# Latent attention: the rotary swap moved from DMAs to a VectorE shuffle, and two load signals in place of one

**Profiler page.** One profiled execution on the slowest core, in us unless ns is written; L12 is line 12 of the kernel. 1 busy time (PEld: TensorE's weight loads), 2 busy tenths in 40 slices (PEclk: granted clock), 3 DMA queues, 4 the chain that ended last, 5 costly groups with the idle time before them and its releaser, 6 DMA issues. The chain is left out here.

```text
span 2571.1 us, 46412 instructions
## 1 busy us (share of the span) xinstructions
PE 2352.5 (91%) x16756; PEld 1955.7 (76%) x16756; DVE 1802.2 (70%) x3346; ACT 1378.4 (54%) x2607; POOL 931.2 (36%) x1042
## 2 busy tenths in 40 slices
PE   7998877999999999999999889999778888999999
PEld 5777654777788777777777678888667776888887
DVE  6888874897778777877787566666566657666664
ACT  5666543777777777777777643332234443333322
POOL 1233334364547454645444312122256641010000
PEclk9999987999999999999999989999889998999999
DMA  4011104433353344333433162332301113132221
GB/s 144 19 44 53 30 14 138 131 112 101 107 150 109 109 111 145 111 105 108 139 108 108 47 200 57 104 97 72 120 9 36 35 62 109 35 78 49 71 58 42
DMA packets 193188, 223.68 MB, mean 87 GB/s; under 512 B 37160, under 2 KB 156608, under 8 KB 189312
## 3 DMA queue, kind: packets, MB, share of 16 engines
q1 hardware_dynamic: 192960, 220.71, 29.9%
HBM read 150.75 MB, written 55.47 MB: 80 GB/s over the span
## 5 line engine op out<-in xcount | busy, mean ns | idle before, releaser
L1271 DVE TENSOR_REDUCE l_negmax<-l_mx 128x1 f32<-128x512 f32 (+3 forms) x608 | 393.2, 652 | 69.0 <-PE l_mx L1665 66.0
L1284 DVE TENSOR_TENSOR l_Plo<-l_s,l_Phi 128x512 fp32r<-128x512 f32 x576 | 391.4, 680 | 12.6 <-ACT l_s L1520 11.6
L1516 ACT ACTIVATE l_Phi<-l_s 128x512 fp32r<-128x512 f32 x576 | 339.1, 589 | 106.1 <-PE l_s L1689 104.3
L1520 ACT ACTIVATE l_s<-l_s 128x512 f32<-128x512 f32 x576 | 341.3, 592 | 0.0
L1665 PE MATMUL l_mx<-l_KK,l_QA 128*128 128x512 f32 (+3 forms) x768 | 281.5, 406 | 42.8 <-DMA l_QB<-l_qd 30.0
L1700 PE MATMUL l_o<-l_Phi,l_V 128*128 128x256 f32 x1152 | 302.1, 284 | 1.7 <-ACT l_Osb L1528 1.7
L1700 PE MATMUL l_o<-l_Plo,l_V 128*128 128x256 f32 x1152 | 299.7, 282 | 0.0
L2836 ACT ACTIVATE m_hidhi<-m_h 128x512 fp32r<-128x512 f32 x168 | 106.2, 632 | 358.4 <-DVE m_h L2685 358.4
L1687 PE MATMUL l_s<-l_QA,l_KK 128*128 128x512 f32 x576 | 250.8, 435 | 0.7 <-DMA l_QB<-l_mrow 0.4
L1700 PEld LDWEIGHTS l_o<-l_Phi,l_V 128*128 128x128 f32 x1152 | 219.5, 191 | 17.1 <-DVE l_Plo L1284 7.1
L1700 PEld LDWEIGHTS l_o<-l_Plo,l_V 128*128 128x128 f32 x1152 | 218.4, 190 | 15.7
(11 more groups left out here) (473 smaller groups left out, 6352.0 us busy)
## 6 DMA issues: line engine op xcount, KB each, us to landing
l_qd<-l_qs SPq DMA_DIRECT2D x256, 128.0 KB, 2.3
l_QA<-l_qd SPq DMA_DIRECT2D x64, 512.0 KB, 3.6
l_QB<-l_qd SPq DMA_DIRECT2D x64, 256.0 KB, 4.4
l_R<-l_rd SPq DMA_DIRECT2D x128, 128.0 KB, 2.9
m_spread<-m_combs SPq DMA_DIRECT2D x62, 256.0 KB, 5.3
m_spread<-m_combs SPq DMA_DIRECT2D x124, 128.0 KB, 5.0
xs<-next_store SPq DMA_DIRECT2D x32, 256.0 KB, 2.0
l_rps<-l_rp SPq DMA_DIRECT2D x128, 64.0 KB, 1.9
```

Source lines behind the costliest of these rows:

```text
L1271: v.tensor_reduce(negmax[:, n % 2, at + h0:at + h1], piece_of(number, chunk), AX.X, ALU.max, negate=True).then_inc(reduced, 1)
L1284: v.tensor_tensor(Plo[:, s % 3, x].rearrange("p h q -> p (h q)"), S2[s % 2][:, x * HALF:(x + 1) * HALF], Phi[:, s % 3, x].rearrange("p h q ...
L1516: a.activation(Phi[:, u // 2 % 3, u % 2].rearrange("p h q -> p (h q)"), scores_of(u), ACT.Exp, scale=L_D ** -0.5).then_inc(exped, 1)
L1520: a.activation(scores_of(u), scores_of(u), ACT.Exp, scale=L_D ** -0.5).then_inc(exped, 1)
```

**Starting point.**

| | us |
|---|---|
| median of 3 runs | 2570.85 (2563.58 to 2577.55) |
| the profiled execution's own time | 2572.85 |
| its span | 2571.1 |
| TensorE matmuls busy | 2352.5 (91%) |
| VectorE busy | 1802.2 (70%) |
| ScalarE busy | 1378.4 (54%) |
| GpSimd busy | 931.2 (36%) |

**Task.**

```python
def _rope(xh):
    ...
    xr = xh.reshape(xh.shape[:-1] + (d // 2, 2))
    x0, x1 = (xr[..., 0], xr[..., 1])
    rot = jnp.stack([x0 * cos - x1 * sin, x0 * sin + x1 * cos], axis=-1)
    return rot.reshape(xh.shape)

def _attention(x, Wq, Wkva, Wkvb, Wo):
    ...
    q = jnp.concatenate([q_nope, _rope(q_rope)], axis=-1)
    k = jnp.concatenate([kv, _rope(k_rope)], axis=-1)
    v = jnp.concatenate([kv, jnp.zeros_like(k_rope)], axis=-1)
    att = jnp.einsum('bhqd,bhkd->bhqk', q, k) / jnp.sqrt(jnp.float32(D))
    ...
    att = jax.nn.softmax(att, axis=-1)
    y = jnp.einsum('bhqk,bhkd->bhqd', att, v)
```

**Patch.** The two DMAs that swap the rotary rows of a step's queries, and the two for each half of a batch's keys, are replaced by a stream shuffle on VectorE (rows exchanged in pairs within each 32 partitions). The query shuffle stands on VectorE just ahead of query_low. QA and QB are signalled on semaphores of their own; the maxima wait for QA alone, and a step's first score waits for QB. On SyncE store_query now stands ahead of place_max. At the start of the stage the copy of the mask moves behind the first shuffles.

```diff
--- before.py
+++ after.py
@@ -1026,7 +1026,6 @@
         stat1, stat2, std_ready, rstd_ready = (signal(n) for n in ("stat1", "stat2", "std", "rstd"))
         normed, scaled, shifted, rmsed = (signal(n) for n in ("normed", "scaled", "shifted", "rmsed"))
         khi, krope, klo, kdup, vhi = (signal(n) for n in ("khi", "krope", "klo", "kdup", "vhi"))
-        kswap = [signal(f"kswap{i}") for i in range(2)]
         scored, weighed, maxed, reduced = (signal(n) for n in ("scored", "weighed", "maxed", "reduced"))
         exped, lowered, evacuated = signal("exped"), signal("lowered"), signal("evacuated")
         joined = signal("joined")
@@ -1034,10 +1033,11 @@
         qact, turned, roped = (signal(n) for n in ("qact", "turned", "roped"))
         inverse, normal, yhigh, ylow = signal("inverse"), signal("normal"), signal("yhigh"), signal("ylow")
         wlow, eload, edged = signal("wlow"), signal("eload"), signal("edged")
-        qswap, qstored, mready = ([signal(f"{n}{i}") for i in range(2)] for n in ("qswap", "qstored", "mready"))
+        qstored, mready = ([signal(f"{n}{i}") for i in range(2)] for n in ("qstored", "mready"))
         sstored, sready, rstored, rready = ([signal(f"{n}{i}") for i in range(2)]
                                             for n in ("sstored", "sready", "rstored", "rready"))
-        qready = [signal(f"qready{i}") for i in range(4)]
+        aready, bready = ([signal(f"{n}{i}") for i in range(4)] for n in ("aready", "bready"))
+        kswap, qswap = signal("kswap"), signal("qswap")
         block = ctx.enter_context(nc.Block())
         freed = {"a": freed_a, "v": freed_v}
         steps = [(m, i) for m in range(L.FIRST, L.LAST + 1) for i in range(UNITS)]
@@ -1074,30 +1074,18 @@
                 sp.dma_start(cb[:, :], ROWSd[2, b, :].partition_broadcast(P)).then_inc(cload, 16)
                 sp.dma_start(sbias[:, :], ROWSd[3, b, :].partition_broadcast(P)).then_inc(cload, 16)
 
-            def swap_keys(b, half):
-                cols = slice(half * HALF, (half + 1) * HALF)
-                sp.wait_ge(freed_a, L.after("piece", (b, L.CKV[half])))
-                for odd in range(2):
-                    sp.dma_start(ks[32 + odd:64:2, cols], kf[33 - odd:64:2, cols]).then_inc(kswap[half], 16)
-
             def double_keys(b, half):
                 cols = slice(half * HALF, (half + 1) * HALF)
                 sp.wait_ge(khi, 2 * b + half + 1)
                 sp.dma_start(KK[64:128, b % 2, cols].bitcast(F32), KK[0:64, b % 2, cols].bitcast(F32))\
                     .then_inc(kdup, 16)
 
-            def swap_query(d):
-                sp.wait_ge(qact, 2 * d + 1)
-                if d >= 2:
-                    sp.wait_ge(roped, d - 1)
-                for odd in range(2):
-                    sp.dma_start(rps[odd:P:2, d % 2], rp[1 - odd:P:2, d % 2]).then_inc(qswap[d % 2], 16)
-
             def store_query(d):
                 sp.wait_ge(roped, d + 1)
                 sp.wait_ge(freed_v, L.after("query", d))
                 if d >= 2:
-                    sp.wait_ge(qready[(d - 2) % 4], 32 * ((d - 2) // 4 + 1))
+                    sp.wait_ge(aready[(d - 2) % 4], 16 * ((d - 2) // 4 + 1))
+                    sp.wait_ge(bready[(d - 2) % 4], 16 * ((d - 2) // 4 + 1))
                 for h in range(4):
                     sp.dma_start(QD[d % 2, :, :, h, :].rearrange("c i x -> i c x"),
                                  qs[32 * h:32 * h + 32, d % 2].bitcast(F32).rearrange("i a c x -> i (a c) x"))\
@@ -1118,10 +1106,9 @@
                 if d >= 4:
                     sp.wait_ge(scored, UNITS * (d - 3))
                 sp.dma_start(QA[:, d % 4].rearrange("p h t q -> p (h t q)").bitcast(F32),
-                             QD[d % 2].rearrange("c i h x -> (c i) (h x)")).then_inc(qready[d % 4], 16)
+                             QD[d % 2].rearrange("c i h x -> (c i) (h x)")).then_inc(aready[d % 4], 16)
                 sp.dma_start(QB[0:64, d % 4].rearrange("p h t q -> p (h t q)").bitcast(F32),
-                             QD[d % 2, 0:2].rearrange("c i h x -> (c i) (h x)"))\
-                    .then_inc(qready[d % 4], 16)
+                             QD[d % 2, 0:2].rearrange("c i h x -> (c i) (h x)")).then_inc(bready[d % 4], 16)
 
             sp.dma_start(w_ln[:, :], W["l_ln1"]).then_inc(lnload, 16)
             sp.dma_start(wqT, W["l_wqT"]).then_inc(qload, 16)
@@ -1137,11 +1124,7 @@
             sp.dma_start(won, W["l_won"]).then_inc(oload, 16)
             sp.dma_start(pairs, W["l_pairs"]).then_inc(oload, 16)
             nxt.clear_finished(sp, sems.used)
-            swap_query(0)
-            swap_keys(0, 0)
             store_query(0)
-            swap_keys(0, 1)
-            swap_query(1)
             load_query(0)
             double_keys(0, 0)
             double_keys(0, 1)
@@ -1157,12 +1140,8 @@
                         sp.wait_ge(rready[r % 2], 32 * (r // 2))
                     sp.dma_start(RD[r % 2].rearrange("o (a e) -> (o a) e", e=8), rsum[:, r % 2, :])\
                         .then_inc(rstored[r % 2], 16)
-                if ahead and ls in (12, 13):
-                    swap_keys(b, ls - 12)
                 if ahead and ls == 13:
                     double_keys(b, 0)
-                if L.asks(d):
-                    swap_query(d)
                 if L.is_step(c):
                     sp.wait_ge(evacuated, 2 * c + 2)
                     if c >= 2:
@@ -1176,10 +1155,10 @@
                     for odd in range(2):
                         sp.dma_start(R[64 * odd:64 * odd + 64, r % 2].rearrange("p t q -> p (t q)"),
                                      RD[r % 2, odd].partition_broadcast(64)).then_inc(rready[r % 2], 16)
+                if L.asks(d):
+                    store_query(d)
                 if L.is_step(m + 1):
                     place_max(m + 1)
-                if L.asks(d):
-                    store_query(d)
                 if L.is_step(c):
                     sp.wait_ge(sstored[c % 2], 32 * (c // 2 + 1))
                     if c >= 2:
@@ -1250,6 +1229,18 @@
                 v.tensor_tensor(V[:, b % 2, :, 96:128], PJ[:, 0:2 * P].rearrange("p (t d) -> p t d", d=LATENT),
                                 V[:, b % 2, :, 64:96].bitcast(F32), ALU.subtract).then_inc(freed_v, 1)
 
+            def swap_query(n):
+                v.wait_ge(qact, 2 * n + 1)
+                if n >= 2:
+                    v.wait_ge(roped, n - 1)
+                v.stream_shuffle(rps[:, n % 2].rearrange("p t q -> p (t q)"),
+                                 rp[:, n % 2].rearrange("p t q -> p (t q)"), swap).then_inc(qswap, 1)
+
+            def swap_keys(b, half):
+                cols = slice(half * HALF, (half + 1) * HALF)
+                v.wait_ge(freed_a, L.after("piece", (b, L.CKV[half])))
+                v.stream_shuffle(ks[32:64, cols], kf[32:64, cols], swap).then_inc(kswap, 1)
+
             def query_low(n):
                 v.wait_ge(qact, 2 * n + 2)
                 v.tensor_tensor(qs[:, n % 2, 1, 0, :], PJ[:, 0:2 * P], qs[:, n % 2, 0, 0, :].bitcast(F32),
@@ -1298,16 +1289,22 @@
                     v.wait_ge(rstored[c % 2], 16 * (c // 2))
                 v.reciprocal(rsum[:, c % 2, :], sums[:, c % 2, :]).then_inc(inverse, 1)
 
+            swap = [i ^ 1 for i in range(32)]
+            swap_query(0)
+            query_low(0)
+            swap_keys(0, 0)
+            swap_keys(0, 1)
+            swap_query(1)
+            query_low(1)
+            value_low(0)
             v.wait_ge(mload, 16)
             v.tensor_copy(maskT[:, :], R[:, 1, 0, 0:P]).then_inc(consts, 1)
-            query_low(0)
-            query_low(1)
-            value_low(0)
             for m, i in steps:
                 u = m * UNITS + i
                 if i == 0 and L.is_step(m - 2):
                     invert(m - 2)
                 if i == 2 and L.asks(m + 3):
+                    swap_query(m + 3)
                     query_low(m + 3)
                 if i in (6, 8) and m % 4 == 2 and m >= 6:
                     add_out((m - 6) // 4, (i - 6) // 2)
@@ -1335,6 +1332,8 @@
                     at = UNITS * (ls - 8) + i - 3
                     if 0 <= at < TT:
                         rms(b, at)
+                    if (ls, i) in ((12, 1), (12, 7)):
+                        swap_keys(b, i // 7)
                     if (ls, i) == (12, 8):
                         value_low(b)
                 if m == 52 and i >= 1:
@@ -1382,7 +1381,7 @@
                 s2 = sin[32:64].rearrange("p t q -> p (t q)")[:, half * HALF:(half + 1) * HALF]
                 settle(krope, 3 * n + 3)
                 g.wait_ge(freed_a, L.after("piece", (b, L.CKV[half])))
-                g.wait_ge(kswap[half], 32 * b + 32)
+                g.wait_ge(kswap, n + 1)
                 g.tensor_tensor(kf[at], kf[at], c2, ALU.mult).then_inc(krope, 1)
                 g.tensor_tensor(ks[at], ks[at], s2, ALU.mult).then_inc(krope, 1)
                 g.wait_ge(krope, 3 * n + 2)
@@ -1401,7 +1400,7 @@
```

(5 more changed lines are left out.)

**After the run.** The edit cost 0.91% of the run time.

| | us |
|---|---|
| before, in the same rounds, median of 5 | 2571.27 (2563.58 to 2578.16) |
| after, median of 5 | 2596.95 (2592.02 to 2598.25) |
| ratio | 1.0091, 95% interval 1.0076 to 1.0106 |

The account below looks back on a forecast made before the run. The prediction took the kernel as bound by TensorE where the change acts and summed 2571 - 45 (loads) - 4 (head) + 8 (VectorE) + 19 (row maxima) = 2549 us. It predicted 2550 us, range 2530 to 2572 us.

Parts of the forecast that it names:

- TensorE bounds the stage: From 700 to 1000 us, matmuls were taken as busy 292.87 of 300 us, VectorE 234.70.
- the wait of the maxima for the query loads: TensorE, first maxima of a step: 47.8 us ahead of weight loads, 30.0 us ahead of matmuls, partly overlapping.
- 45 us were taken for the loads: TensorE's true loss waiting for query loads at a step's first maxima; nearly all 45 us should go.
- 4 for the head of the stage: Key swaps at the start of the stage: perhaps 4 us gained.
- 8 charged for VectorE: 64 more VectorE passes of about 0.4 us, about half hidden by its wait for ScalarE: 8 us cost.
- the shuffle lets the loads land 2 us sooner: Query swap: the shuffle lets GpSimd start some 2 us earlier, shortening the chain that makes the query loads.
- the row maxima would land late: On SyncE, row maxima go out after four query stores, landing up to 2 us later: 64 steps at 0.3, 19 us.
- The strongest way to the other side: Each first score waits 1 us for row maxima, VectorE costs 8 us: 2594 us; slower by over 0.5%, chance 0.10.

**Why the prediction was wrong.**

The main cause of the measured outcome is one line's place: on SyncE, the four stores of the queries were moved ahead of the two DMAs of the row maxima. TensorE then idles ahead of the first score of 41 of the 64 steps, 66.9 us in all before weight loads, where the kernel before had 1.4 us. With only this order undone the kernel takes 2545.96 us instead of 2596.95, and that idle is 2.2 us. With only this order added to the kernel before, it takes 2636.82 us against 2573.44, and the idle, named there as the wait for the row maxima, is 87.4 us.

Point by point:

- That TensorE bounds the stage, and that what it lost there was mostly the wait of the maxima for the query loads, was right. Counting the two loads apart, with nothing else, took the kernel from 2573.44 to 2546.43 us.
- That nearly all of this wait would go was right for the changed kernel: no row of it is left. But its worth was put too high. 45 us were taken for the loads, 4 for the head of the stage, and 8 charged for VectorE, 41 us net without the order; the changed kernel without the new order gained 27.5 us (2573.44 to 2545.96). The stores' earlier place, which removes the rest of that wait, costs more than it brings. The 4 us for the head were about right: TensorE's wait for the first keys fell from 8.8 us to 5.7 in the changed kernel and to 4.6 without the new order.
- That the shuffle lets the loads land 2 us sooner was the step that failed on the side of the gain. The queries are ready about 2 us sooner, but the forecast took this for the loads too, and didn't ask when SyncE comes to the stores. With the order of before and the loads split, the queries lie ready a median of 2.9 us before SyncE issues their stores, against 0.7 us without the shuffles, and the shuffles add nothing (2546.43 us without them, 2545.96 with them). Even with the stores moved ahead they lie ready a median of 1.5 us. Alone, without the split, the shuffles gain 13.7 us.
- That the row maxima would land late was seen, with the right mechanism and the right 2 us of issues: they are ready a mean of 3.0 us before they are issued, and were 0.9. The term was mis-sized, and this is the step that failed. 0.3 us a step over 64 steps, 19 us, was charged; the trace has 1.6 us in each of 41 steps, 66.9 us, and undoing the order gave back 51.0 us. This term decided the sign: with 51 us in place of 19 the forecast's own sum comes to 2581 us, above the 2571 it started from.
- The strongest way to the other side, a wait of 1 us in each step for the row maxima and 2594 us in all, was given a chance of only 0.10 for a loss of over 0.5%. The 64 us of idle are close to the 66.9, but its total is near 2596.95 us by luck: it took the gain for 41 us where 27.5 were measured, and the cost of the order for 64 us where 51.0 were.
- That the additional passes on VectorE matter little was right for the balance of the shuffles: they are there unchanged in the kernel that takes 2545.96 us, as much as without them. What the passes cost by themselves, against the 8 us charged, was not isolated. They take 444 ns each for queries (forecast about 0.4 us).

The forecast never worked out how much the row maxima had to spare, and the trace of the kernel before has it. In the step where their first issue begins at 814.72 us, the weight load of the next step's first score is this one:

```profile
817.80 0.19 PEld L1687 LDWEIGHTS l_s<-l_QA,l_KK 128*128 128x128 f32 x1
```

That is 3.08 us later, of which the row maxima need about 2.44 (in 32 of its 41 stalls the changed kernel resumes 2.43 to 2.48 us after that issue), so 0.6 us are to spare. Over all steps the median is 0.8 us, and 42 of the 64 steps have less than 2 us. By an estimate from these distances, a delay of 2.0 us in each step makes 56 us of idle in 42 steps, which is near the 66.9 us in 41 steps that came.

The idle ahead of weight loads of maxima and first scores accounts for most of the 51.0 us between the changed kernel and the one with the order undone: 66.9 + 10.6 us in the first, 2.2 + 31.0 us in the second, 44.3 us more. The totals of the two profiles divide the whole. The same 16756 matmuls are busy 2357.5 us in the changed kernel and 2345.0 us with the order undone, 12.5 us more, and TensorE does no matmul for 236.8 us against 199.0, 37.8 us more; that is the 50.3 us between the two spans. As the matmuls are the same ones, the 12.5 us are put down to the clock, which was granted at 0.962 over the whole run against 0.970. From 720 to 1020 us the mean granted clock is 0.97 in the changed kernel and 1.00 with the order undone. After one stall of 2.29 us ahead of a weight load TensorE resumes at full clock, but from 828.8 to 832 us the granted clock is 0.51, the lower of its two levels (1.2 and not 2.4 GHz), and a 512-column score matmul takes 0.63 us instead of 0.40:

```profile
827.56 0.47 PE L1687 MATMUL l_s<-l_QA,l_KK 128*128 128x512 f32 x1 [2.12 <-issue]
827.87 0.40 PE L1689 MATMUL l_s<-l_QB,l_KL 65*128 65x512 f32 x1
...
828.92 0.63 PE L1687 MATMUL l_s<-l_QA,l_KK 128*128 128x512 f32 x1
```

**What to carry to other kernels.**

Before moving a DMA issue on a queue that runs in program order, work out for every transfer behind it how long before its use it lands, and add the issue time that is put ahead of it: here 2 us of issues ahead of a load with a median of 0.8 us to spare cost 51 us, though the trace of before showed almost no wait for that load (1.4 us). No wait in a trace doesn't mean that there is time to spare. A producer made faster brings nothing while its output waits for the queue that ships it; compare the time at which data is ready with the time at which its DMA is issued. And a semaphore that counts two loads holds back a consumer that needs only the first: to count them apart was here the whole gain, 27 us (95% interval 21 to 35), by a few lines.

**What the runs showed of the hardware.**

A VectorE pass over 4 columns of the changed kernel took 0.66 us where its fastest took 0.145 us (the first row gives the least, the median and the most of 64 passes, in ns):

```profile
L1267 DVE TENSOR_TENSOR l_negmax<-l_negmax x64: 145/183/723, 422.4 to 1465.4; 128x4 f32<-128x4 f32 x64
...
836.26 0.66 DVE L1267 TENSOR_TENSOR l_negmax<-l_negmax 128x4 f32<-128x4 f32 x1
...
836.16 0.74 POOL L1408 TENSOR_TENSOR l_rp<-l_rp,l_rps 128x256 f32<-128x256 f32 x1
```

It ends at 836.92 us, when GpSimd's addition (836.16 to 836.90) ends. Of the 64 passes 28 took over 0.3 us, and each of them ends within 0.1 us of the end of a GpSimd pass; in the kernel before there were 4 such passes. The Trainium skill ("SBUF — State Buffer", section "SBUF: two separate sides") has the two engines share a port pair that one instruction holds to its end, VectorE contending with two SBUF inputs; the rows agree. The shuffle lets GpSimd start sooner, on top of this pass, whose mean rose from 183 ns to 322 (to 318 with the shuffles alone, 189 with the split alone); in sum 8.9 us on VectorE, which the measured times don't show.

The shuffle itself took 444 ns for 128x256 and 720 ns for 32x512 float32, 276 ns for 256 more columns, 1.08 ns a column (on 128 and on 32 partitions, which is taken to make no difference). The Trainium skill ("VectorE: DVE Perf Modes", section "The perf-mode tier table (the rule you actually need)") gives it one speed only, about 2400 ns for 2048 elements, by an estimate 1.17 ns each; the two agree within a tenth.
